# Attention over 16 head pairs: a new chunk's sums take the next bank of the ring of maxima's tiles, and the old sums' bank joins the ring behind them

## Chip, cores and metric

The kernel runs on one core of a Trainium2 chip. The metric is the device time of one execution in microseconds (us); the median of three runs is given, beside the time of one execution that the hardware profiler recorded.

## The reference

Two layers, each an attention-like block and a feed-forward block, each followed by a residual sum and a layer norm. The change lies in the first block, a causal differential attention over 2048 rows of 512 channels with 16 heads, each head a pair of softmaxes:

```python
q = (x @ Wq).reshape(b, t, 2 * H, HD).transpose(0, 2, 1, 3) * scaling     # H = 16, HD = 16, t = 2048
k = (x @ Wk).reshape(b, t, 2 * H, HD).transpose(0, 2, 1, 3)
v = (x @ Wv).reshape(b, t, H, 2 * HD).transpose(0, 2, 1, 3)
scores = jnp.einsum('bhqd,bhkd->bhqk', q, k)
aw = jax.nn.softmax((scores + causal).astype(jnp.float32), axis=-1)
aw = aw.reshape(b, H, 2, t, t)
aw = aw[:, :, 0] - lam * aw[:, :, 1]
attn = jnp.einsum('bhqk,bhkd->bhqd', aw, v)
```

A per-head RMS norm and the output product follow; then routed experts, a selective-scan block and a gated feed-forward block, none of which the change touches.

## The kernel before

`attention` (L347) is one stage of the program. It works through 16 head pairs (`p`, `PAIRS`), and in each through 40 units (`units`, L360): four chunks `c` of 512 queries, and in chunk `c` the key blocks `j` of 128 keys up to the diagonal, so 4, 8, 12 and 16 units. The last unit of a chunk is in `ends` (L363: units 3, 11, 23, 39). The last four units of a chunk lie on the diagonal and are 512, 384, 256 and 128 queries wide (`width`).

Softmax needs each row's maximum first. The maxima of a pair are found one pair ahead, from 40 tiles of scores (`tiles`, L361), 128 queries by up to 512 keys, each for the two softmaxes `s`. `step_tiles` (L373) says which tile goes with which unit: from unit 33 on the first tiles of the pair after next, before it the rest of the next pair's; in the first pair 40 tiles go into 33 units, so some units have two; the last pair has no tiles at all.

The order of the work is written out by hand per engine, and semaphores join the engines. In a step (one unit) TensorE does, in this order (L603 to L622): wait for the exponentials of this unit (`exped`), `scores` for the unit two ahead (`LEAD` = 2; L560, into one of two double banks `prob_scores`), `max_scores` for one tile (two matmuls, L552), at unit 34 the turn of the maxima (`turn_maxima`, L599), then `times_v` (L583), the product of the unit's exponentials with V. `times_v` adds up in the bank `times_v` (`po`, L438) over the units of a chunk; a ones column in V gives the sums. One step after a chunk's last unit, `turn_out` (L592) transposes the finished sums. ScalarE takes the exponentials (L628), and after the exponential of the unit two behind a chunk's end it copies the sums out of `po` into `outT` (L662), which frees `po` (`po_free`). VectorE takes the maxima of the tiles (L684, L681 on the diagonal), copies the turned maxima (L698), and `combine`s the turned sums into the output (L704 to L714). GpSimd masks the diagonal blocks of the exponentials (L482).

Eight banks of PSUM are in use: four for `prob_scores`, one for `po`, and three for a ring (`ring`, `RING` = 3, L436). The tiles of maxima, the turned maxima and the turned sums all go through the ring, in the order in which `place` (L385 to L397) numbers them; number `n` takes bank `n % 3`. VectorE increments `emptied` once for each, in the same order. `await_ring(n)` (L539) makes TensorE wait until number `n - 3` has been emptied. For a tile's two numbers there is one wait, that of the second (L549). Before the first unit of a chunk `times_v` waits for ScalarE's copy of the previous chunk (L576 to L578); `turn_out` waits for its ring bank and for the same copy (L589, L590). There are 63 such changes of chunk: units 0, 4, 12 and 24 of every pair but for the first unit of all.

With several waits ahead of one instruction, the first rides on the instruction and the others stand before it as rows of their own (EVENT_SEMAPHORE).

Of the kernel before, what the change touches and what calls it, by code (L numbers as in the profile page):

```python
# [2 lines left out]

# [3 lines left out]
F32 = mybir.dt.float32  # L7
# [3 lines left out]
ACT = mybir.ActivationFunctionType  # L11
# [3 lines left out]
P = 128  # L15
# [4 lines left out]
CHUNK = 512  # L20
NCH = T // CHUNK
# [5 lines left out]
PAIRS = 16  # L27
# [319 lines left out]
def attention(nc, g, QD, KD, scan_w, next_w):  # L347
# [11 lines left out]
    LEAD, NPT, RING, NQK = 2, 4, 3, 3  # L359
    units = [(c, j) for c in range(NCH) for j in range(4 * c + 4)]  # L360
    tiles = [(i, c) for i in range(TT) for c in range(i // 4 + 1)]  # L361
    NU, NM = len(units), len(tiles)
# [22 lines left out]
    place = {}  # L385
# [10 lines left out]
                place["out", p, ends.index(u - 1)] = len(place)  # L396
    place["out", PAIRS - 1, NCH - 1] = len(place)  # L397

    SPLIT_AT = (15, 17, 26, 28, 30, 32)
    by_unit = {11: 2, 23: 4}  # L400
    Wg, WoT, norm_table, W_parts, Wo_parts = scan_w
# [15 lines left out]
    with ExitStack() as ctx:  # L417
# [15 lines left out]
        w_norm = sb("w_norm", [P, NT - N_IN, 2])  # L433
        w_in, w_out = [[g.sem(f"split_{n}{b}") for b in range(2)] for n in ("raw_in", "parts_out")]
        norm_in, w_scaled, w_high, w_low = (g.sem("split_" + n) for n in ("norm_in", "scaled", "high", "low"))
        ring = [ctx.enter_context(nc.psum_tensor(f"ring{i}", [P, CHUNK], F32)) for i in range(RING)]  # L436
        pb = [ctx.enter_context(nc.psum_tensor(f"prob_scores{i}", [P, 2, CHUNK], F32)) for i in range(2)]
        po = ctx.enter_context(nc.psum_tensor("times_v", [P, CHUNK], F32))  # L438
        setup, mp_clear = g.sem("at_setup"), g.sem("max_parts_clear")
        loaded, max_in = [[g.sem(f"{n}{b}") for b in range(NQK)] for n in ("at_loaded", "at_max_in")]  # L440
        filled, emptied = g.sem("ring_filled"), g.sem("ring_emptied")
# [17 lines left out]
        with nc.Block() as block:  # L459
# [74 lines left out]
            @block.tensor  # L534
            def _(pe):
                def slot(n):
                    return ring[n % RING]

                def await_ring(n):  # L539

                    if n >= RING:
                        pe.wait_ge(emptied, n - RING + 1)

                def max_scores(q, t):
                    i, c = tiles[t]
                    w = tile_width(t)
                    if t == 0 and q > 1:
                        pe.wait_ge(loaded[q % NQK], loads(q))
                    await_ring(place["max", q, t, 1])  # L549
                    for s in range(2):  # L550
                        rows = slice(64 * s, 64 * s + PARTS)
                        pe.matmul(slot(place["max", q, t, s])[:, 0:w], QS[q % NQK][rows, i * P:(i + 1) * P],  # L552
                                  KS[q % NQK][rows, c * CHUNK:c * CHUNK + w], start=True, stop=True).then_inc(filled, 1)

                def scores(b, u):
                    c, j = units[u]
                    w = width(u)
                    for s in range(2):
                        rows = slice(64 * s, 64 * s + FULL)
                        mm = pe.matmul(pb[u % 2][:, s, 0:w], KS[b][rows, j * P:(j + 1) * P],  # L560
                                       QS[b][rows, (c + 1) * CHUNK - w:(c + 1) * CHUNK], start=True, stop=True)
                    mm.then_inc(scored, 1)

                def times_v(p, u):

                    c, j = units[u]
                    w = width(u)
                    if u in diag:
                        pe.wait_ge(hidden, p * ND + diag.index(u) + 1)
                    else:  # L570
                        pe.wait_ge(exped, p * NU + u + 1)
                    if u == 0:
                        pe.wait_ge(v_staged, p + 1)
                        if p == 0:
                            pe.wait_ge(setup, 4)
                    if j == 0:  # L576
                        if p or c:
                            pe.wait_ge(po_free, p * NCH + c)  # L578
                    halves = 2 if w > 256 else 1
                    h = w // halves  # L580
                    for n in range(halves):
                        for s in range(2):
                            mm = pe.matmul(po[MV * s:MV * (s + 1), CHUNK - w + n * h:CHUNK - w + (n + 1) * h], VS[p % 2][:, j, :],  # L583
                                           PT[u % NPT][:, s, n * h:(n + 1) * h], start=(j == 0 and n == 0), stop=(j == 4 * c + 3))
                    mm.then_inc(pt_free, 1)

                def turn_out(p, c):
                    n = place["out", p, c]
                    await_ring(n)  # L589
                    pe.wait_ge(po_free, p * NCH + c + 1)  # L590
                    for k in range(4):
                        mm = pe.transpose(slot(n)[:, k * P:(k + 1) * P], OT[c % 2][:, k * P:(k + 1) * P], g.ident[:, :])  # L592
                    mm.then_inc(filled, 1)

                def turn_maxima(q):
                    n = place["turn", q]
                    await_ring(n)
                    pe.wait_ge(max_low, q)
                    pe.transpose(slot(n)[:, 0:P], mp[:, :].bitcast(F32), g.ident[:, :]).then_inc(filled, 1)  # L599

                for u in range(LEAD):
                    scores(0, u)
                for p in range(PAIRS):  # L603
                    for u in range(NU):
                        n = p * NU + u
                        to = p + (u + LEAD) // NU
                        if to < PAIRS:
                            if u + LEAD == NU:
                                pe.wait_ge(max_in[to % NQK], rows(to))

                            pe.wait_ge(exped, n + 1)
                            scores(to % NQK, (u + LEAD) % NU)
                        for q, t in step_tiles(p, u):
                            max_scores(q, t)
                        if u == TURN_AT and p + 1 < PAIRS:
                            turn_maxima(p + 1)
                        times_v(p, u)
                        if u == 0 and p:
                            turn_out(p - 1, NCH - 1)
                        if u - 1 in ends:  # L620
                            turn_out(p, ends.index(u - 1))
                turn_out(PAIRS - 1, NCH - 1)  # L622

            @block.scalar
            def _(act):
                def exp(u):
                    w = width(u)
                    act.activation(PT[u % NPT][:, :, 0:w], pb[u % 2][:, :, 0:w], ACT.Exp).then_inc(exped, 1)  # L628

                def split_high(k):  # L630
                    raw = w_raw[:, k % 2, :]
                    act.wait_ge(w_in[k % 2], 16 * (k // 2 + 1))
                    if k >= N_IN:
                        j = k - N_IN
                        if j == 0:
                            act.wait_ge(norm_in, 16)
                        act.activation(raw, raw, ACT.Copy, scale=w_norm[:, j, 1:2]).then_inc(w_scaled, 1)
                        act.wait_ge(w_scaled, j + 1)
                    if k >= 2:
                        act.wait_ge(w_out[k % 2], 32 * (k // 2))  # L640
                    act.activation(w_hi[:, k % 2, :], raw, ACT.Copy).then_inc(w_high, 1)  # L641

                for n in range(PAIRS * NU + LEAD):
                    if n < PAIRS * NU:
                        act.wait_ge(scored, n + 1)
                        if n >= NPT:
                            act.wait_ge(pt_free, n - NPT + 1)
                        exp(n % NU)
                        if n % NU in SPLIT_AT:
                            split_high(n // NU * len(SPLIT_AT) + SPLIT_AT.index(n % NU))  # L650
                        if n // NU == PAIRS - 1 and n % NU in UP_AT:
                            k = UP_AT.index(n % NU)
                            if k == 0:
                                act.wait_ge(next_in, 16 * len(next_w))

                                act.wait_ge(scored, (PAIRS - 1) * NU)
                            act.activation(up_hi[:, piece(k)], g.raw_up[:, piece(k)], ACT.Copy).then_inc(up_high, 1)
                    if n >= LEAD and (n - LEAD) % NU in ends:

                        c = ends.index((n - LEAD) % NU)  # L660
                        act.wait_ge(pt_free, n - LEAD + 1)
                        act.activation(OT[c % 2][:, :], po[:, :], ACT.Copy).then_inc(po_free, 1)  # L662
                act.wait_ge(rms_ready, 1)
                act.activation(g.ms[:, 0:NORMED, :], g.ms[:, 0:NORMED, :], ACT.Sqrt).then_inc(rms_root, 1)

            @block.vector
            def _(dve):
                def slot(n):
                    return ring[n % RING]

                def maxima(q, t):
                    i, c = tiles[t]
# [1973 lines left out]
```

## Time and profile before

| | us |
|---|---|
| median of three runs | 3516.53 |
| the three runs | 3509.52, 3516.53, 3518.81 |
| the profiled execution, its own time | 3512.04 |
| its span, first to last instruction | 3510.1 |
| the attention stage in it, from its first matmul to the copy of the last sums | about 165 to 1218 |
| TensorE busy in the span | 3358.2 (96%) |
| VectorE, ScalarE, GpSimd busy in the span | 2681.0, 2105.8, 882.1 |

The span starts with the first instruction and ends with the last; the 1.9 us beside it lie outside both. Between about 220 and 1150 us the attention stage repeats pair for pair (one every 65.43 us); before it stand the first pair and after it the last, which are different.

How rows are read: a timeline row gives start and length in us, engine, line, operation, tile written and read, shape, how many instructions are merged in it, and in brackets the engine's idle time before it and what ended that. Idle times under 0.15 us have no bracket. PEld rows are TensorE's weight loads.

### The profile page before, as it was taken

The numbers are of one execution on the slowest core, as the hardware profiler recorded it, in microseconds if no ns is written. First come the engines' busy times: TensorE is split into PE (matmuls) and PEld (weight loads), VectorE is DVE, ScalarE is ACT, GpSimd is POOL, SyncE is SP. The second block draws the span as 40 slices with busy tenths as digits, with TensorE's granted clock in tenths as the row PEclk, the third lists the DMA queues.
The fourth block names the chain that finished last, engine by engine and source line by source line (L and its number), as shares of the span: only waits on it lengthen the run. The fifth ranks groups of instructions, "written<-read, shape, count | busy, mean of one in ns | idle before, by whom it ended". The sixth has DMA issues, their size and how long they took to land. (4 is left out here: it accounts for less than half of the span.)

```text
span 3510.1 us, 58281 instructions
## 1 busy us (share of the span) xinstructions
PE 3358.2 (96%) x20672; PEld 2372.0 (68%) x20672; DVE 2681.0 (76%) x5226; ACT 2105.8 (60%) x3377; POOL 882.1 (25%) x819
## 2 busy tenths in 40 slices
PE   9899999999999898987999999999999999989998
PEld 7644444444444476766777777777777777768886
DVE  4577777777777484566999989999999899974444
ACT  3156666666666733444777777777777777763332
POOL 0012222222212300001344434444444334430000
PEclk9999999999999998998999999999999999999999
DMA  7333443443442311246666766677667866640100
GB/s 246 80 85 91 110 91 91 111 90 95 110 87 79 124 43 33 75 158 220 228 231 220 257 236 226 225 259 244 223 219 245 283 223 232 227 156 28 37 13 24
DMA packets 264224, 531.43 MB, mean 151 GB/s; under 512 B 32000, under 2 KB 54656, under 8 KB 260736
## 3 DMA queue, kind: packets, MB, share of 16 engines
q1 hardware_dynamic: 263936, 527.71, 47.6%
q8 instruction: 166, 2.72, 0.3%
q14 instruction: 122, 1.00, 0.1%
HBM read 430.60 MB, written 96.47 MB: 150 GB/s over the span
## 5 line engine op out<-in xcount | busy, mean ns | idle before, releaser
L628 ACT ACTIVATE probs<-prob_scores 128x1024 f32<-128x1024 f32 (+3 forms) x640 | 572.8, 896 | 379.8 <-PE prob_scores L560 372.2
L583 PE MATMUL times_v<-probs,VS 128*64 128x256 f32 (+2 forms) x4608 | 612.1, 382 | 17.5 <-ACT outT L662 12.7
L684 DVE TENSOR_REDUCE part_max<-ring 128x1 f32<-128x512 f32 x720 | 463.0, 686 | 112.6 <-PE ring L552 111.0
L49 PE MATMUL sc_pip<-QS,KS 128*128 128x512 f32 x1024 | 451.6, 441 | 11.6 <-PEq L2544 4.7
L583 PEld LDWEIGHTS times_v<-probs,VS 128*64 128x64 f32 x4608 | 279.5, 136 | 256.7 <-issue 161.4
L51 PE MATMUL sc_pip<-QS 128*128 128x512 f32 x1024 | 402.6, 393 | 0.0
L50 PE MATMUL sc_pip<-KS,QS 128*128 128x512 f32 x1024 | 400.8, 391 | 0.0
L1803 POOL TENSOR_TENSOR sc_xdd<-sc_xdt,sc_small 128x512 f32<-128x512 f32 x128 | 244.9, 1913 | 568.6 <-DVE sc_xdt L2056 568.6
L1965 ACT ACTIVATE sc_M<-sc_later,sc_small 128x128 f32<-128x128 f32 x1024 | 311.8, 389 | 0.0
L560 PE MATMUL prob_scores<-QS,KS 50*128 50x512 f32 (+3 forms) x1280 | 298.5, 463 | 3.7 <-PEq L142 1.9
L2047 DVE SCALAR_TENSOR_TENSOR masked_scores<-sc_xr,sc_chan,masked_scores 128x512 f32<-128x512 f32 x384 | 290.9, 758 | 13.6
L560 PEld LDWEIGHTS prob_scores<-QS,KS 50*128 50x128 f32 x1280 | 119.2, 183 | 216.2 <-ACT probs L628 118.1
L681 DVE CUSTOM_DVE_ANT_0 masked_scores<-ring,later_keys 128x128 f32<-128x128 f32 x480 | 216.4, 488 | 57.8 <-PE ring L552 55.0
L49 PEld LDWEIGHTS sc_pip<-QS,KS 128*128 128x128 f32 x1024 | 192.9, 188 | 83.8 <-issue 35.3
L552 PE MATMUL ring<-KS,QS 48*128 48x512 f32 (+3 forms) x1200 | 234.2, 386 | 14.4 <-DVE part_max L684 12.6
L1824 POOL TENSOR_TENSOR sc_ssq<-sc_ssq,sc_sq 128x512 f32<-128x512 f32 x112 | 163.9, 1463 | 297.4 <-ACT sc_sq L2003 297.4
L50 PEld LDWEIGHTS sc_pip<-KS,QS 128*128 128x128 f32 x1024 | 193.0, 188 | 67.2 <-issue 29.2
L51 PEld LDWEIGHTS sc_pip<-QS 128*128 128x128 f32 x1024 | 192.7, 188 | 42.5
L482 POOL TENSOR_SCALAR_AFFINE_SELECT probs<-probs 128x256 f32<-128x256 f32 x256 | 104.8, 410 | 445.9 <-ACT probs L628 445.9
L2093 DVE TENSOR_TENSOR sc_gl<-sc_gx,sc_gh 128x512 fp32r<-128x512 f32 x128 | 216.3, 1690 | 0.1
L1855 PE MATMUL sc_py<-sc_M,sc_xdt 128*64 128x128 f32 x2048 | 206.5, 280 | 7.1 <-DVE sc_M L2067 7.1
L489 POOL TENSOR_TENSOR w_lo<-w_raw,w_hi 128x512 fp32r<-128x512 f32 x96 | 122.8, 1279 | 359.6 <-ACT w_hi L641 359.6
(397 smaller groups left out, 7162.9 us busy)
## 6 DMA issues: line engine op xcount, KB each, us to landing
sc_later<-scan_acum SPq DMA_DIRECT2D x128, 512.0 KB, 4.8
sc_ce<-scan_expa SPq DMA_DIRECT2D x128, 512.0 KB, 5.4
QS<-scan_W_high SPq DMA_DIRECT2D x252, 256.0 KB, 2.8
KS<-scan_W_low SPq DMA_DIRECT2D x252, 256.0 KB, 3.4
sc_woh<-scan_Wo_high SPq DMA_DIRECT2D x128, 256.0 KB, 4.1
sc_wol<-scan_Wo_low SPq DMA_DIRECT2D x128, 256.0 KB, 4.8
w_raw<-in_Wg SPq DMA_DIRECT2D x64, 256.0 KB, 2.9
scan_W_high<-w_hi SPq DMA_DIRECT2D x64, 256.0 KB, 2.0
```

The lines of the kernel that those rows point to most:

```text
L49: pe.matmul(out, ll, rh, start=start, stop=False)
L50: pe.matmul(out, lh, rl, start=False, stop=False)
L51: return pe.matmul(out, lh, rh, start=False, stop=stop)
L552: pe.matmul(slot(place["max", q, t, s])[:, 0:w], QS[q % NQK][rows, i * P:(i + 1) * P], KS[q % NQK][rows, c * CHUNK:c * CHUNK + w], start=T ...
L560: mm = pe.matmul(pb[u % 2][:, s, 0:w], KS[b][rows, j * P:(j + 1) * P], QS[b][rows, (c + 1) * CHUNK - w:(c + 1) * CHUNK], start=True, stop= ...
L583: mm = pe.matmul(po[MV * s:MV * (s + 1), CHUNK - w + n * h:CHUNK - w + (n + 1) * h], VS[p % 2][:, j, :], PT[u % NPT][:, s, n * h:(n + 1) * ...
L628: act.activation(PT[u % NPT][:, :, 0:w], pb[u % 2][:, :, 0:w], ACT.Exp).then_inc(exped, 1)
L681: dve.tensor_tensor_reduce(out=masked_out[:, s, 0:w], in0=slot(n)[:, 0:w], in1=later[:, CHUNK - w:], scale=1.0, scalar=NEG, op0=ALU.add, o ...
L684: dve.tensor_reduce(to, slot(n)[:, 0:w], AX.X, ALU.max).then_inc(emptied, 1)
L1803: pool.tensor_tensor(xdd[t % 2][:, :, :], xdt[t % 2][:, :, :], bc(t, 1), ALU.mult).then_inc(xdd_made, 1)
L1965: act.activation(M[t % 2][:, h, :], later[t % 2][:, h, :], ACT.Relu, bias=small[b % 2][:, c, 3, h:h + 1], scale=-1.0).then_inc(relued, 1)
L2047: dve.scalar_tensor_tensor(out=to, in0=src, scalar=w, in1=to, op0=ALU.mult, op1=ALU.add).then_inc(conv if last else conv_step, 1)
```

## The change

The ring gets a fourth bank, which is at first the bank of the sums; the separate tensor `times_v` is gone, so eight banks are in use as before. A plan made at build time hands out the banks in the order of `place`. When the turned sums of a chunk come up, the next chunk's sums take the bank at the head of the ring (the one whose last holder is the oldest); the old sums' bank is put at the head instead, and the turned sums take it. `before[who]` keeps who held the bank last, and `await_ring` waits for that holder: for `emptied` where it was a tile or a turn, for `po_free` where it was sums. `times_v` waits for the holder of its new bank where it waited for ScalarE's copy. `max_scores` has a wait for each of a tile's two numbers where it had one.

```diff
+    bank_of, before, held = {}, {}, {}
+    ring_banks, sums_bank = deque(range(RING)), RING
+    kinds = {n: kind for kind, n in place.items()}
+
+    def take(who, bank):
+        bank_of[who], before[who], held[bank] = bank, held.get(bank), who
+
+    take(("sums", 0), sums_bank)
+    for n in range(len(place)):
+        if kinds[n][0] == "out":
+            m = kinds[n][1] * NCH + kinds[n][2] + 1
+            if m < PAIRS * NCH:
+                old, sums_bank = sums_bank, ring_banks.popleft()
+                take(("sums", m), sums_bank)
+                ring_banks.appendleft(old)
+            else:
+                ring_banks.appendleft(sums_bank)
+        ring_banks.append(ring_banks.popleft())
+        take(n, ring_banks[-1])
...
-        ring = [ctx.enter_context(nc.psum_tensor(f"ring{i}", [P, CHUNK], F32)) for i in range(RING)]
+        ring = [ctx.enter_context(nc.psum_tensor(f"ring{i}", [P, CHUNK], F32)) for i in range(RING + 1)]
...
-        po = ctx.enter_context(nc.psum_tensor("times_v", [P, CHUNK], F32))
...
                 def slot(n):
-                    return ring[n % RING]
+                    return ring[bank_of[n]]
 
                 def await_ring(n):
 
-                    if n >= RING:
-                        pe.wait_ge(emptied, n - RING + 1)
+                    old = before[n]
+                    if old is not None and old in kinds:
+                        pe.wait_ge(emptied, old + 1)
+                    elif old is not None:
+                        pe.wait_ge(po_free, old[1] + 1)
...
-                    await_ring(place["max", q, t, 1])
+                    for s in range(2):
+                        await_ring(place["max", q, t, s])
...
                     if j == 0:
-                        if p or c:
-                            pe.wait_ge(po_free, p * NCH + c)
+                        await_ring(("sums", p * NCH + c))
+                    po = ring[bank_of["sums", p * NCH + c]]
...
-                        act.activation(OT[c % 2][:, :], po[:, :], ACT.Copy).then_inc(po_free, 1)
+                        act.activation(OT[c % 2][:, :], ring[bank_of["sums", (n - LEAD) // NU * NCH + c]][:, :], ACT.Copy).then_inc(po_free, 1)
```

VectorE's `slot` changes as TensorE's does.

## Rows read from the trace of the kernel before

**Rows 1.** Busy time by stage: stretch, length, busy of each engine (instructions), PEclk.

```profile
220.00:1150.00 930.00, 909.14 (x6593) 451.86 (x6593) 719.83 (x1927) 591.74 (x736) 210.34 (x325) 1.00 0.39 97
```

**Rows 2.** TensorE's group of L583 between 220 and 1150: busy, mean ns, idle before.

```profile
L583 PE MATMUL times_v<-probs,VS 128*64 128x256 f32 (+1 forms) x4083 | 542.0, 381 | 10.1 <-ACT outT L662 8.9
```

**Rows 3.** Waits between 220 and 1150: us in total, times, longest.

```profile
DVE inv_sums L704 <- PE ring L592: 44.9, 56, 1.1
PEld ring L552 <- DVE part_max L684: 38.0, 101, 1.2
...
PE ring L552 <- DVE part_max L684: 9.5, 31, 0.8
PE times_v L583 <- ACT outT L662: 8.9, 42, 0.3
```

**Rows 4.** Who waited for ScalarE's copy of the sums, whole span: us, times.

```profile
  PE times_v L583: 12.7, 47
```

**Rows 5.** Timelines of three engines at unit 0 of the sixth pair.

```profile
506.20 0.59 ACT L662 ACTIVATE outT<-times_v 128x512 f32<-128x512 f32 x1
506.33 0.68 DVE L684 TENSOR_REDUCE part_max<-ring 128x1 f32<-128x512 f32 x1
506.94 1.08 PE L583 MATMUL times_v<-probs,VS 128*64 128x256 f32 x8
```

**Rows 6.** Timelines of two engines at unit 24 of the seventh pair.

```profile
610.62 0.68 DVE L684 TENSOR_REDUCE part_max<-ring 128x1 f32<-128x512 f32 x1
611.40 1.08 PE L583 MATMUL times_v<-probs,VS 128*64 128x256 f32 x8 [0.26 <-ACT outT L662]
```

**Rows 7.** Timeline at unit 4 of the sixth pair.

```profile
512.29 1.29 DVE L684 TENSOR_REDUCE part_max<-ring 128x1 f32<-128x512 f32 x2 [0.20 <-PE ring L552]
...
512.99 0.59 ACT L662 ACTIVATE outT<-times_v 128x512 f32<-128x512 f32 x1
...
513.72 1.08 PE L583 MATMUL times_v<-probs,VS 128*64 128x256 f32 x8 [0.19 <-ACT outT L662]
```

**Rows 8.** Timeline at unit 4 of the first pair, whose unit has two tiles.

```profile
178.56 1.29 DVE L684 TENSOR_REDUCE part_max<-ring 128x1 f32<-128x512 f32 x2
...
179.57 1.08 PE L583 MATMUL times_v<-probs,VS 128*64 128x256 f32 x8
```

**Rows 9.** Timeline of TensorE around unit 4 of the last pair.

```profile
1165.05 0.49 PE L560 MATMUL prob_scores<-QS,KS 50*128 50x512 f32 x2
1166.45 1.08 PE L583 MATMUL times_v<-probs,VS 128*64 128x256 f32 x8 [0.90 <-ACT outT L662]
...
1168.05 0.49 PE L560 MATMUL prob_scores<-QS,KS 50*128 50x512 f32 x2
1168.48 1.08 PE L583 MATMUL times_v<-probs,VS 128*64 128x256 f32 x8
```

**Rows 10.** Later waits of TensorE in the last pair, timeline.

```profile
1209.30 0.50 PE L560 MATMUL prob_scores<-QS,KS 50*128 50x512 f32 x2 [0.89 <-ACT probs L628]
...
1215.02 1.08 PE L583 MATMUL times_v<-probs,VS 128*64 128x256 f32 x8 [1.06 <-POOL probs L482]
```

**Rows 11.** Instructions of line 542: ns min/median/max, first and last start us.

```profile
L542 PEldq EVENT_SEMAPHORE  x14: 51/51/51, 234.3 to 1085.1; - x14
```

**Rows 12.** Timeline of TensorE at units 32 and 33 of the seventh pair.

```profile
625.33 0.50 PE L560 MATMUL prob_scores<-QS,KS 50*128 50x512 f32 x2
625.67 0.40 PE L552 MATMUL ring<-KS,QS 48*128 48x512 f32 x2
...
627.01 0.49 PE L560 MATMUL prob_scores<-QS,KS 50*128 50x512 f32 x2
627.35 0.23 PE L552 MATMUL ring<-KS,QS 48*128 48x128 f32 x2
```

**Rows 13.** Timelines of VectorE and weight loads at unit 12 of the sixth pair.

```profile
525.04 0.69 DVE L684 TENSOR_REDUCE part_max<-ring 128x1 f32<-128x512 f32 x1 [0.46 <-PE ring L552]
...
525.79 0.19 PEld L552 LDWEIGHTS ring<-KS,QS 48*128 48x128 f32 x2 [0.29 <-DVE part_max L684]
```

More of the change, by code:

```diff
@@ L1 @@
 import math
+from collections import deque
 from contextlib import ExitStack
@@ L668, in slot @@
                 def slot(n):
-                    return ring[n % RING]
+                    return ring[bank_of[n]]
                 def maxima(q, t):
```

## The prediction

> **What bounds the kernel now.** I read the busy time by stage first. In the stretch in which the attention stage repeats, TensorE is busy 909.1 of 930.0 us at the full granted clock (1.00, the 2.4 GHz level), VectorE 719.8, ScalarE 591.7 [rows 1]. So TensorE sets the time there, and only some 21 us of its idle time can be had. The view of its groups and that of the waits say where they lie: 10.1 us ahead of `times_v` (L583), of which 8.9 us in 42 waits end with ScalarE's copy of the sums (L662) [rows 2, 3], and 9.5 us in 31 waits ahead of the tiles of maxima (L552), which end with VectorE's maxima [rows 3]. The 42 are three in each of 14 pairs, units 4, 12 and 24; at unit 0 the wait is under 0.15 us and so in no list. Over the whole stage the copy ends 47 waits with 12.7 us [rows 4]. That is all that this change addresses, 0.36% of the profiled execution.
>
> **What takes the copy's place.** The new sums take the bank at the head of the ring. In `place` the turned sums come right behind the tile of the same unit, so the three banks of the ring were last held by this tile's two numbers and by the second number of the tile before. The head is the last of these, number n - 3 where n is the turned sums. That is the very number that `turn_out` waits for before the change; now `times_v` waits for it, ahead of the unit's eight products instead of behind them. For all other numbers the bank's last holder stays n - 3, as with three banks in turn, and `turn_out` waits for the copy, as it did already. So the change comes to this: at 63 changes of chunk `times_v` waits for VectorE's maximum of the second half of the previous unit's tile instead of for ScalarE's copy. Which of the two ends later is read from the timelines of one pair. From the end of the copy to `times_v` pass 0.14 to 0.15 us [rows 5, 7]; the wait on VectorE has the same form (a row of its own ahead of the weight load), so I give it 0.15 us too.
>
> Unit 0: the copy ends at 506.79, the maximum at 507.01; `times_v` started at 506.94 and will start at 507.16, 0.22 us later [rows 5]. Unit 24: the maximum ends at 611.30, so 611.45 against 611.40, 0.05 us later [rows 6]. Unit 4: maximum and copy both end at 513.58, so nothing moves [rows 7]; unit 12 repeats this pattern. The reason is one: ahead of a change of chunk come the short units of the diagonal, VectorE has two 512-wide maxima (0.68 us each) for each of them and falls behind, so the bank at the ring's head is given up as late as the copy is done. What is queued behind the new wait on TensorE is the unit's products, the turned sums and the next unit's scores. VectorE's `combine` hangs on the turned sums and is idle until they come, 44.9 us in 56 waits [rows 3], so it moves along with TensorE and nothing catches the delay. Pairs 2 to 15 (14 pairs): 14 x (0.22 + 0.05) = **+3.8 us**.
>
> First pair: its unit 4 has two tiles, and the number waited for is the second half of the first one; its maximum ends at 179.85, so `times_v` starts at 180.00 instead of 179.57, +0.43 us [rows 8]. Its units 12 and 24 I put at 0.05 and 0.25, like the lower and the upper of the pairs behind: **+0.7 us** in all (bounds 0, where a later wait on VectorE in that pair takes it up, and 0.7).
>
> Last pair: there are no tiles, so the ring's head is long free, and the copy's wait goes without a new one. Scores at 1165.05, `times_v` at 1166.45, where without a wait it follows 0.43 us after the scores (1168.05, 1168.48): 0.97 us gained [rows 9], of which 0.90 is shown as idle. `turn_out` follows a unit's products about 1.0 us behind their start, and by then the copy is done. Units 12 and 24 repeat that, unit 0 has narrower scores and some 0.1 less: 3 x 0.97 + 0.88 = **-3.8 us**. What is late next there are two waits of 0.89 and 1.06 us, on ScalarE's exponentials and on GpSimd's masks, which come behind a chain of weight splits and DMA [rows 10]. That chain starts from exponentials that follow TensorE's scores, so I let it move along; the other bound is 0, if it keeps its times.
>
> **The second wait of each tile.** `max_scores` has two waits on `emptied` where it had one: 600 more rows on TensorE's queue (15 pairs x 40 tiles). Such a row is 51 ns long, and line 542 has 14 of them already, where the tile also waits for the pair's load [rows 11]. There the tile's matmul follows the scores by 0.34 us (627.01 to 627.35), and one unit earlier, without such a row, by 0.34 us too (625.33 to 625.67) [rows 12]: the queue reads it while TensorE is still at work on the scores. Where the ring is free in time I cost it at nothing, then. Where TensorE stands at this wait it is different: the first of several waits rides on the instruction, and the second, which here is the later one, gets the row of its own. A weight load with the wait on itself starts 0.06 us after VectorE's end (525.73 to 525.79 [rows 13]); by the row of its own it takes the 0.15 us of above, 0.09 more. The Trainium skill, Perfetto Trace Analysis, Identifying Dependency Chains, says that such rows may be put in ahead of an instruction that waits on several engines; the 14 rows agree, and whether two waits on one semaphore become two rows no row here shows. The tiles that hold up TensorE are the 31 of the waits, and with the first pair some 35: 35 x 0.09 = **+3.2 us**. Bounds: 0, if both waits are merged into one, and 0.09 x 113 = 10.2, if every weight load that waited for VectorE counts (101 in that stretch [rows 3] and a dozen ahead of it). I take the 35, since the other weight loads wait while TensorE still has the scores to do.
>
> Sum: 3.8 + 0.7 - 3.8 + 3.2 = **+3.9 us**, on the profiled execution's own 3512.04 us 3515.9 us. The median of the runs is 4.5 us above that execution, which gives 3520.4; the runs reach from 3509.5 to 3518.8. I take the middle, **3518 us**.
>
> **Rivals.** (a) *The copy overlaps and nothing replaces it.* If the bank that the sums get were free in time, the waits on the copy would go: 12.7 us, 14 x 0.08 at unit 0 and the last pair's remainder of 0.3, some 14 us, and 3502 us. Against it stand the ends of VectorE's maxima in rows 5 to 8. For it: those are one pair's rows, and a change of 0.2 us in the order of TensorE and VectorE could let VectorE catch up. The Trainium skill, Perfetto Trace Analysis, Optimizing Tensor Performance, has a rule to this effect, that independent groups of matmuls should rotate through PSUM banks so that the evacuation of one overlaps the next; by it alone the gain would be these 14 us, and in the last pair the trace agrees with it (0.97 us of a wait with nothing behind), in the others the rotation ends at a bank that is still being read.
>
> (b) *The second wait is not covered.* Each of the 600 rows holds up TensorE's queue for its 51 ns: +30.6 us, and with the other terms 3549 us. It decides from 17 ns on average, above which the kernel is slower by over 0.3%. For it: TensorE has nearly no idle time in which to lose them. Against it: rows 12.
>
> (c) *Nothing at all*: the new wait ends when the old one did at every unit, and the last pair's chain keeps its times. Then 3516.5 us; it lies in the forecast's own range.
>
> **How the numbers follow.** About 0.3% (10.5 us) is what a measurement of this kernel can tell from no change. Forecast with its bounds and (c): 0.87; its sum lies between -0.9 us (0.15 a little less, the second waits merged, the first pair's part taken up) and +14 us (all bounds on the upper side), so some 0.04 of it is slower by over 0.3%. (a) 0.06, of which 0.05 is faster by over 0.3%. (b) 0.07, slower. So faster 0.05, same 0.84, slower 0.11. The range runs from 3508 us (the lowest run, less 1) to 3529 us (3516.5 with the upper bound, 12 us, where the pairs do not all come together); it leaves out (a), (b) and little of the forecast.
>
> **What would show it.** Right, if ahead of L583 the waits on ScalarE's copy are gone and waits on VectorE's maximum (L684) of 0.2 to 0.5 us stand in their place, three or four in a pair; if `turn_out` follows as before; if the stage's repeating part gets 4 to 7 us longer and the last pair some 3.8 us shorter; if line 542 has some 600 rows of 51 ns. Wrong, if the waits on L684 ahead of L583 are absent or shorter than the copy's (then (a)), or if the tile's matmul follows the scores by more than 0.34 us in units where nothing waits (then (b)).

## The result, and the profile after

The changed kernel takes 3525.58 us (median of 14 runs, 3520.45 to 3534.39), the kernel before 3518.22 us (median of 14, with the three of above): a ratio of 1.0022, with a 95% interval from 1.0015 to 1.003. It is slower by some 7.7 us (5.3 to 10.6; 7.4 by the medians), and under the 0.3% of the forecast's classes. The profiled execution took 3527.77 us, its span 3525.9 us. Of the 15.7 us that it is longer than the profiled execution before, 10.6 lie in the attention stage and 4.9 behind it, where nothing was changed (2292.3 us before, 2297.2 now; 2292 to 2302 in the 13 profiles below).

TensorE's groups in the changed kernel, between 225 and 1160 us, the same 14 pairs (columns as in [rows 2]); `times_v` is now L610 and writes into the ring, the tiles of maxima are L579:

```profile
L610 PE MATMUL ring<-probs,VS 128*64 128x256 f32 (+1 forms) x4072 | 540.3, 381 | 8.6 <-DVE part_max L711 6.0
...
L579 PE MATMUL ring<-KS,QS 48*128 48x512 f32 (+3 forms) x1132 | 221.9, 384 | 15.9 <-DVE part_max L711 13.1
```

And the waits in that stretch (us in total, times, longest):

```profile
DVE inv_sums L731 <- PE ring L619: 45.9, 56, 1.1
PEld ring L579 <- DVE part_max L711: 42.4, 101, 1.3
...
PE ring L579 <- DVE part_max L711: 13.1, 44, 0.9
...
PE ring L610 <- DVE part_max L711: 6.0, 28, 0.2
```

No wait ahead of the products ends with ScalarE's copy any more; 6.0 us in 28 waits, two in a pair, end with VectorE's maximum (L711, L684 before) in its place [rows 2, 3]. The idle time ahead of the tiles grew from 9.5 us in 31 waits to 13.1 us in 44. VectorE waits for the turned sums as before, 45.9 us against 44.9.

Unit 0 of the sixth pair in the changed kernel, timelines of ScalarE, VectorE and TensorE put together:

```profile
514.48 0.59 ACT L689 ACTIVATE outT<-ring 128x512 f32<-128x512 f32 x1
514.61 0.68 DVE L711 TENSOR_REDUCE part_max<-ring 128x1 f32<-128x512 f32 x1
514.84 0.39 PE L579 MATMUL ring<-KS,QS 48*128 48x256 f32 x2 [0.19 <-DVE part_max L711]
515.44 1.08 PE L610 MATMUL ring<-probs,VS 128*64 128x256 f32 x8 [0.21 <-DVE part_max L711]
```

The copy ends at 515.07, VectorE's maximum at 515.29, and the products start 0.15 us behind the later one. Before, they started 0.15 us behind the copy [rows 5]. That is the 0.22 us of the forecast.

Where the time went I read from the starts of the products of every unit, the changed kernel's against those of before; each step of the difference is a cost at that unit. In the seventh pair (and in all 14 alike, to 0.02 us) the steps are: unit 0 +0.22, unit 2 +0.09, unit 4 +0.01, unit 6 +0.09, unit 14 +0.10, unit 23 +0.09, unit 24 +0.02, the rest -0.04. Together a pair takes 66.00 us instead of 65.43. In the last pair: unit 0 -0.83, units 4, 12 and 24 -0.96 each, unit 31 +1.22, unit 33 -0.75.

The last pair's unit 4 in the changed kernel, to be laid beside [rows 9]: the products follow the scores by 0.44 us with no wait.

```profile
1178.30 0.51 PE L587 MATMUL prob_scores<-QS,KS 50*128 50x512 f32 x2
1178.74 1.08 PE L610 MATMUL ring<-probs,VS 128*64 128x256 f32 x8
1179.75 0.66 PE L619 MATMUL ring<-ident,outT 128*128 128x128 f32 x4
```

Later in that pair, TensorE and ScalarE:

```profile
1214.68 0.72 ACT L664 ACTIVATE w_raw<-w_raw,w_norm 128x512 f32<-128x512 f32 x1 [1.21 <-DMA w_raw<-in_WoT]
...
1217.02 0.50 PE L587 MATMUL prob_scores<-QS,KS 50*128 50x512 f32 x2 [1.15 <-ACT probs L655]
...
1225.85 1.08 PE L610 MATMUL ring<-probs,VS 128*64 128x256 f32 x8 [1.06 <-POOL probs L505]
```

ScalarE now waits 1.21 us for a weight's DMA, and that comes back to TensorE as 1.15 us ahead of a unit's scores; of it 0.75 us is had back at the wait that stood at 1209.30 before [rows 10]. Behind that wait, too, stood a weight's DMA, one split later:

```profile
1206.95 0.72 ACT L637 ACTIVATE w_raw<-w_raw,w_norm 128x512 f32<-128x512 f32 x1 [0.97 <-DMA w_raw<-in_WoT]
```

So this wait was there before the change, and now comes one split earlier and is longer.

The first pair took 79.2 us from its unit 1 to the second pair's, against 73.3. Most of that goes with the clock. Between 175 and 188 us, after the stage's start (columns: stretch, length, busy of PE, PEld, DVE, ACT, POOL, PEclk, DMA), before:

```profile
175.00:188.00 13.00, 12.22 (x90) 5.99 (x87) 9.40 (x31) 6.92 (x8) 1.22 (x3) 1.00 0.67 82
```

and in the changed kernel:

```profile
175.00:188.00 13.00, 12.00 (x52) 5.58 (x49) 6.75 (x23) 4.70 (x5) 0.05 (x1) 0.51 0.66 82
```

The granted clock is 0.51, nearly all of it at the lower level (1.2 GHz), where it had risen to 2.4 GHz before. Whether the change does that is one of the questions below.

### The profile page after: what moved, and what is told of

Its sections match the earlier page's. It is cut to its first block and busy times, and to the rows that moved or that the text cites. A ratio compares the mean times of both kernels' runs of the same rounds, so it can differ in the third digit from the quotient of the medians.

```text
span 3525.9 us, 58865 instructions
## 1 busy us (share of the span) xinstructions
PE 3368.6 (96%) x20672; PEld 2380.6 (68%) x20672; DVE 2680.6 (76%) x5226; ACT 2106.6 (60%) x3377; POOL 884.1 (25%) x819
## 5 line engine op out<-in xcount | busy, mean ns | idle before, releaser
L610 PE MATMUL ring<-probs,VS 128*64 128x256 f32 (+2 forms) x4608 | 614.6, 383 | 12.7 <-DVE part_max L711 6.2
L711 DVE TENSOR_REDUCE part_max<-ring 128x1 f32<-128x512 f32 x720 | 463.5, 686 | 118.2 <-PE ring L579 114.9
L610 PEld LDWEIGHTS ring<-probs,VS 128*64 128x64 f32 x4608 | 280.1, 136 | 250.8 <-issue 158.3
L579 PE MATMUL ring<-KS,QS 48*128 48x512 f32 (+3 forms) x1200 | 236.7, 387 | 19.9 <-DVE part_max L711 16.5
```

Source lines behind the costliest of these rows:

```text
L711: dve.tensor_reduce(to, slot(n)[:, 0:w], AX.X, ALU.max).then_inc(emptied, 1)
```

## Experiments

The theory: the change costs 0.22 us per pair because VectorE's maximum ends later than the copy at unit 0, and 0.35 us because the later of a tile's two waits now stands in a row of its own; it gains in the last pair, where no tiles are. The rivals: the banks themselves cost, or each of the 600 rows does. One pair is taken from unit 1 of the seventh to unit 1 of the eighth (starts of the products), the first pair likewise from its own unit 1 to the second's, and the last from its unit 1 to the last product of the stage (its unit 0 counts in the one ahead). Where a clock is given below, it is that of 175 to 188 us.

| kernel | one pair, us | first pair | last pair |
|---|---|---|---|
| before | 65.43 | 73.31 | 55.09 |
| changed | 66.00 | 79.19 | 52.68 |
| changed, again | 65.97 | 77.38 | 52.69 |
| second wait alone | 65.78 | 79.30 | 54.23 |
| changed, one wait | 65.63 | 74.03 | 52.76 |
| changed, waits reversed | 65.63 | 74.22 | 52.49 |
| banks change in the last pair alone | 65.41 | 73.51 | 52.61 |
| short maxima, old bank | 65.41 | 78.00 | 55.22 |
| short maxima, changing banks | 63.91 | 79.16 | 52.88 |
| narrow tiles, old bank | 65.98 | 77.06 | 54.93 |
| narrow tiles, changing banks | 63.34 | 78.78 | 52.92 |
| turn later | 64.34 | 76.32 | 52.29 |
| narrow tiles, changing banks, turn later | 62.47 | 74.05 | 51.77 |

The pair given stands for pairs 2 to 11, most of which agree to 0.1 us. In pairs 12 to 14 the short maxima with changing banks take 62.8 us, and the narrow tiles with changing banks 62.8 to 62.9; with the turn later as well, pairs 11 to 14 take 62.7 to 63.1. In the last pair ScalarE's wait for a weight's DMA varies between profiles: with one bank it is 0.97 us before, none with the second wait alone (whose last pair is 0.9 us shorter), 0.79 and 1.09 us in the other two; with changing banks the longest is 0.29 to 1.34 us.

**The second wait alone.**

```diff
-                    await_ring(place["max", q, t, 1])
+                    for s in range(2):
+                        await_ring(place["max", q, t, s])
```

> The kernel before with one part of the change alone: two waits ahead of each tile of maxima instead of one, the banks as before. Theory (the later of the two waits stands in a row of its own and releases the tile 0.09 us later wherever TensorE stands at it): the repeating pair grows from 65.43 us by four times 0.09 to about 65.78 us, with steps of 0.09 at units 2, 6, 14 and 23 and none at units 0, 4, 12 and 24. Rival (the cost comes from the banks, not from the wait rows): the pair stays at 65.43 us.

Measured: 65.78 us, with steps of +0.09, +0.08, +0.10 and +0.09 at units 2, 6, 14 and 23 (unit 24 takes 0.09 off, unit 26 puts it on again). The banks have no part in this 0.35 us.

**One wait, changing banks** (the edit of above undone in the changed kernel).

> The changed kernel with one wait ahead of each tile, that of its second number, as before the change; the banks as changed. Theory (0.22 us per pair from VectorE's maximum at unit 0, the rest of the 0.57 us from the second waits): the pair takes 65.43 + 0.22 = 65.65 us, and the whole kernel comes to within some 1 us of the kernel before, 5 us under the changed one. Rival (all of the growth comes from the banks): the pair stays at 66.00 us.

Measured: 65.63 us; +0.22 at unit 0, +0.05 at unit 24, -0.05 at unit 26. The ratio to the kernel before is 1.0006 (0.9996 to 1.0016), so nothing that can be told from no change. Waits between 400 and 1100 us:

```profile
PE ring L609 <- DVE part_max L710: 10.5, 42, 0.3
PE ring L578 <- DVE part_max L710: 5.2, 21, 0.4
```

With one wait, 42 waits of 0.25 us ahead of the products (L609 here) end with VectorE; the kernel before had 31 waits with 6.6 us on the copy in that stretch.

**The two waits reversed.**

```diff
-                    for s in range(2):
+                    for s in (1, 0):
                         await_ring(place["max", q, t, s])
```

> The changed kernel with the two waits of a tile in the other order: the later-ending one first, so that it rides on the weight load and the one that has long ended gets the row of its own. The number of rows is the same. Theory (what costs is the later release where TensorE stands at the wait): the pair takes 65.65 us, as with one wait. Rival (each of the some 600 rows costs time of the queue): the pair stays at 66.00 us.

Measured: 65.63 us, the same as with one wait. So the rows by their number cost nothing; it is which of the two waits stands in the row. In the changed kernel there are 661 such rows (L566, the new chunks' waits among them), as with the waits reversed; with one wait there are 77:

```profile
L566 PEldq EVENT_SEMAPHORE  x661: 51/51/51, 175.0 to 1204.9; - x166
```

One tile at unit 14 of the sixth pair shows the release. Changed kernel, VectorE's end of the tile before and TensorE's weight load:

```profile
538.52 0.08 DVE L708 DVE_READ_ACCUMULATOR2_ANT part_max<- 128x1 f32 x1
...
538.72 0.21 PEld L579 LDWEIGHTS ring<-KS,QS 48*128 48x128 f32 x2 [0.15 <-DVE part_max L708]
...
539.18 0.65 PE L610 MATMUL ring<-probs,VS 128*64 128x256 f32 x4
```

and the same in the kernel before:

```profile
529.84 0.08 DVE L681 DVE_READ_ACCUMULATOR2_ANT part_max<- 128x1 f32 x1
...
529.98 0.19 PEld L552 LDWEIGHTS ring<-KS,QS 48*128 48x128 f32 x2
...
530.41 0.87 PE L583 MATMUL times_v<-probs,VS 128*64 128x256 f32 x6
```

VectorE's end to the weight load: 0.12 us (538.60 to 538.72) with the row, 0.06 us (529.92 to 529.98) with the wait on the load. The tile's two loads then take 0.21 instead of 0.19 us, and the unit's products start 0.58 us behind VectorE's end instead of 0.49 (539.18, 530.41). That is the step of 0.09.

**Banks change in the last pair alone** (one wait a tile).

```diff
-            if m < PAIRS * NCH:
+            if m < (PAIRS - 1) * NCH:
+                take(("sums", m), sums_bank)
+            elif m < PAIRS * NCH:
```

> The sums change banks in the last pair alone, where no tiles are in the ring; in the other pairs they keep their bank and wait for the copy as before, with one wait a tile. Theory: the pair takes 65.43 us as before, and the last pair is shorter by 3 to 4 us, four steps of 0.84 to 0.97 us at units 0, 4, 12 and 24, of which some 0.5 us is given back around unit 31, where the weight splits hold up ScalarE. Rival (the last pair's end is set by the chain of splits and DMA): the last pair ends no earlier than before.

Measured: 65.41 us a pair; the last pair has the steps -0.84, -0.97, -0.96, -0.96, then +1.15 at unit 31 and -0.75 at unit 33, 3.3 us in all. The gain of the change is all in the pair without tiles. One execution took 3516.45 us, which tells nothing against the 3512.96 to 3523.0 of the kernel before beside it.

**VectorE early, first by leaving work out.** The maximum of the tile at a chunk's last unit reads 64 of 512 keys, in the kernel before and in the changed one (with one wait):

```diff
-                            dve.tensor_reduce(to, slot(n)[:, 0:w], AX.X, ALU.max).then_inc(emptied, 1)
+                            dve.tensor_reduce(to, slot(n)[:, 0:w // 8 if q > 1 and t in (6, 10, 18, 30) else w], AX.X, ALU.max).then_inc(emptied, 1)
```

> The kernel before, but VectorE's maximum of the tile at each chunk's last unit (tiles 6, 10, 18 and 30 of a pair, from the third pair's tiles on) reads 64 of its 512 keys, so the row maxima leave out 448 keys there. VectorE is some 1.1 us earlier at each change of chunk. Theory: the copy still ends the wait ahead of the new chunk's products, so those waits stay; the pair only loses the waits of the tiles ahead of it (units 0, 4, 12, 24, then the stalls behind), down to some 65.0 us.

> The changed kernel with one wait a tile, and VectorE's maxima shortened in the same way (64 of 512 keys at tiles 6, 10, 18 and 30). Theory (in the changed kernel VectorE's maximum holds back the new chunk's products): the bank is free in time, the waits ahead of the new chunk's products go, and the pair is shorter than that of the kernel before with the same shortening by 0.5 to 1.0 us. Rival (changing banks costs time by itself, or the products are held by something else): no shorter than that one.

Measured: 65.41 us with the old bank, no shorter than before (I had expected some 65.0), and 63.91 us with changing banks. TensorE's waits between 400 and 1100 us, old bank:

```profile
PE times_v L583 <- ACT outT L662: 19.0, 42, 0.5
...
PE ring L552 <- DVE part_max L684: 5.8, 21, 0.4
```

and changing banks:

```profile
PE ring L578 <- DVE part_max L710: 9.3, 19, 0.9
```

With the old bank, the time that VectorE's earlier end frees is lost to the copy at once: 19.0 us against 6.6 in the same stretch with full maxima. With changing banks no wait of 0.15 us or more stands ahead of the products; the steps in the seventh pair are -0.51, -0.49, -0.49 and -0.58 at units 0, 4, 12 and 24, and +0.57 at unit 26, where the tile then waits for VectorE (in the twelfth pair -0.58 there). This is what the forecast's rival (a) described, under the condition that it named.

**VectorE early, without leaving work out.** The 40 tiles of a pair in another order: the 256-wide and the 128-wide ones of the diagonal at the last two units of each chunk.

```diff
+    narrow = [[(4 * a + k, a) for a in range(NCH)] for k in (0, 1)]
+    tiles = [t for t in tiles if t not in narrow[0] + narrow[1]]
+    for n, at in enumerate((6, 10, 18, 30)):
+        tiles.insert(at - 1, narrow[1][n])
+        tiles.insert(at, narrow[0][n])
```

> The changed kernel with one wait a tile and the tiles of maxima in another order: the 256-wide and 128-wide ones on the diagonal stand at the last two units of each chunk, so that VectorE is done early at a change of chunk without leaving any work out. Theory (VectorE's maximum holds back the new chunk's products, and the change of banks gains once it does not): the pair falls from 65.63 us by about the 1.5 to 2 us that the shortened maxima gave. Rival (that gain came from the work left out): VectorE has as much to do in the whole pair as before, the stalls move to other units and the pair stays above 65 us.

> The kernel before (one bank for the sums) with the tiles in the order of the narrow-tiles run. Theory (the copy holds back the new chunk's products as soon as nothing else does, and only the change of banks takes that away): the pair stays near 65.4 us (64.9 to 65.6), 1.5 to 2.5 us above the 63.34 us of the same order with changing banks. Rival (the order of the tiles alone makes the gain): the pair falls to some 63.3 us here too.

Measured: 63.34 us with changing banks and one wait, 65.98 us with the old bank, which is more than I had expected (up to 65.6). TensorE's share and waits between 400 and 1100 us, changing banks:

```profile
400.00:1100.00 700.00, 694.66 (x5149) 345.40 (x5145) 560.92 (x1503) 461.50 (x576) 164.00 (x255) 1.00 0.39 99
```

```profile
PE ring L583 <- DVE part_max L715: 4.8, 19, 0.3
```

and the old bank:

```profile
400.00:1100.00 700.00, 669.54 (x4931) 334.44 (x4930) 539.43 (x1436) 443.08 (x550) 157.33 (x242) 1.00 0.39 98
```

```profile
PE times_v L588 <- ACT outT L667: 24.3, 41, 0.6
```

With one bank the copy now holds the products 0.59 us at each of 41 changes of chunk, and the pair is 0.55 us longer than in the kernel before. Once the sums change banks it is 2.6 us shorter than that, and 2.1 us shorter than in the kernel before. One execution took 3490.36 us, against a median of 3518.38 for the kernel before beside it.

**The turn later.** At a change of chunk VectorE also stands idle ahead of the turned sums, 0.8 us on average (44.9 us in 56 waits [rows 3]). The sums are now turned one unit later and ahead of that unit's products (the banks change in the last pair alone, one wait):

```diff
-                        times_v(p, u)
-                        if u == 0 and p:
+                        if u == 1 and p:
                             turn_out(p - 1, NCH - 1)
-                        if u - 1 in ends:
-                            turn_out(p, ends.index(u - 1))
+                        if u - 2 in ends:
+                            turn_out(p, ends.index(u - 2))
+                        times_v(p, u)
```

`place` and VectorE's `combine` move likewise.

> Sums change banks in the last pair alone, one wait a tile, and beside that the turn of a finished chunk's sums stands one unit later and ahead of that unit's products with V, on TensorE and VectorE alike. Theory: VectorE's idle time of 0.6 to 1.1 us ahead of its work on the turned sums goes, so it falls behind less and the stalls of 0.2 to 0.3 us ahead of the tiles two units behind a change of chunk go: the pair from 65.43 to some 64.6 us, the last pair shorter by 3 us, and the kernel faster than before by some 12 to 15 us (0.4%). Rival (the turn now waits on VectorE ahead of the products, in the place of the stalls): the pair stays at 65.4 us or grows, and only the 3 us of the last pair are gained.

Measured: 64.34 us a pair, and a ratio of 0.9951 to the kernel before (0.9937 to 0.9965), 17 us. What waits of TensorE are left between 400 and 1100 us:

```profile
PE ring L611 <- ACT outT L690: 4.8, 21, 0.3
...
PE ring L580 <- DVE part_max L709: 0.3, 1, 0.3
```

The waits of TensorE ahead of the tiles have gone from 6.0 to 0.3 us, and VectorE's on the turned sums (34.1 us before in that stretch) are no longer in the list. The copy's remain.

**Both together.** Narrow tiles, the turn later, and banks that change in all pairs; the old sums' bank joins the head of the ring as soon as the new sums have theirs, which is now one unit ahead of the turn. A tile waits for its second number alone, unless the bank of its first held sums before:

```diff
+            c, j = units[u]
+            if j == 0:
+                old, sums_bank = sums_bank, ring_banks.popleft()
+                take(("sums", p * NCH + c), sums_bank)
+                if old is not None:
+                    ring_banks.appendleft(old)
```

> The same order of the tiles and the change of banks in all pairs, with the later turn of the sums (one unit later, ahead of the products). Theory: both gains add, since one takes away VectorE's idle time ahead of the turned sums and the other its lag at the end of a chunk: the pair some 62.5 to 63.5 us, the kernel 25 to 40 us faster than before. Rival (VectorE is late somewhere in the pair whatever the order): the pair about 64.3 us, as with the later turn alone.

Measured: 62.47 us a pair; 3474.77 us (median of 4), a ratio of 0.9877 (0.986 to 0.9893): 43 us faster than the kernel before, somewhat more than I had expected. TensorE is shown busy for 699.07 of the 700 us between 400 and 1100 us, and two short waits are left:

```profile
400.00:1100.00 700.00, 699.07 (x5203) 347.61 (x5203) 566.49 (x1516) 465.69 (x583) 164.21 (x258) 1.00 0.39 99
```

```profile
PE prob_scores L603 <- DMA QS<-neg_max_turned: 0.5, 1, 0.5
PE prob_scores L603 <- ACT probs L671: 0.2, 1, 0.2
```

How much of this is the change of banks isn't known: narrow tiles and a later turn with one bank were not run.

**The first pair's clock.** In the changed kernel and with the second wait alone, the two kernels with the later wait in a row, the first pair took 79 us; that made the rows a suspect.

> The changed kernel once more, for the first pair. In the changed kernel and in the one with the second waits alone the clock stayed at half for 20.48 us at the start of this stage and the first pair took 79.2 to 79.3 us; in the others it was 6.83 us and 73.3 to 74.2 us. If the second waits cause it, the first pair takes some 79 us again. If it is when the low clock begins against the start of the stage (0.5 us behind it in those two, 1.6 to 2.1 us in the others), the first pair takes some 74.5 us where it begins late, and 79 us where it begins early.

Measured: 77.38 us in this second profile of the changed kernel, whose clock between 175 and 188 us is neither the one nor the other:

```profile
175.00:188.00 13.00, 11.81 (x72) 5.60 (x68) 8.09 (x27) 6.31 (x7) 0.72 (x2) 0.82 0.57 69
```

The kernel before with the short maxima settles half of it, since its first pair is the kernel before's to the instruction up to unit 38 or so; it took 78.00 us:

```profile
175.00:188.00 13.00, 12.22 (x54) 5.47 (x52) 6.56 (x23) 4.70 (x5) 0.00 (x0) 0.51 0.67 82
```

So the low clock there needs nothing of the change. In all 13 profiles the first pair's time goes with how long after the stage's first matmul the clock had fallen: 0.35 to 0.67 us in the five that took 78 us and more, 0.76 to 1.25 us in the three with 76 to 77.4 us, 1.62 to 2.15 us in the five with 73 to 74.2 us. The two go together; no run shows which of them, or what third thing, is the cause. Whether the changed kernel falls in the early case more often than the kernel before stays open: there are too few profiles of each.

## Why the prediction was right, and where it was off

The sum was +3.9 us and the forecast 3518 us (1.5 us above the median known then); the change is +7.4 us by the medians. Direction of the sum, class and range held, and its size was half. The range of 21 us is wide beside a change of 7.4, so that it held says little; the steps say more:

- *VectorE's maximum takes the copy's place.* Right, at the unit and in size: +0.22 us at unit 0, 14 times; nothing at units 4 and 12. At unit 24 it is +0.05 as forecast with one wait, and +0.02 in the changed kernel, where unit 23 has paid 0.09 already. That nothing catches the delay holds for unit 0 alone: with one wait the 0.05 us of unit 24 is given back at unit 26. So the 14 pairs lose 14 x 0.22 = 3.1 us by it, not 3.8. Of the waits of 0.2 to 0.5 us, three or four in a pair, the kernel with one wait has four; the changed kernel has two, because at units 4 and 12 the tile ahead of the products now starts 0.08 us later and their wait shrinks from 0.19 to 0.09 us.
- *The first pair, +0.7 us.* With one wait and the clock risen it is 0.7 to 0.9 us, of which 0.22 belongs to the second pair's unit 0 by the way it is taken; so 0.5 to 0.7. By units (one wait) it is +0.43 at unit 4 and +0.05 at unit 12, as worked out; the +0.27 of unit 24 is given back at unit 26. The clock's 5 us in the profiled execution were not among the terms, and need not be put down to the change.
- *The last pair, -3.8 us.* The gain at its four units is 3.72 us as worked out; 0.47 us came back at units 31 and 33. The step that failed is that the chain of splits and DMA moves along: one weight's DMA did not, and ScalarE waited 1.21 us for it, where it had waited 0.97 us one split later. That is -3.25 us, in this profile; the wait varies, as said above.
- *The second wait, +3.2 us.* The mechanism was right, and the 0.09 us too (0.08 to 0.10 at each place); the number of places was not. I took the 31 waits in which TensorE is shown idle, two in a pair (units 2 and 26). The four that cost in each pair are at units 2, 6, 14 and 23; unit 26 costs nothing in the changed kernel, and units 6, 14 and 23 show no idle time of TensorE in the kernel before. There the weight load has waited 0.08 to 0.16 us for VectorE, but the matmul had just enough cover. 14 x 0.35 = 4.9 us, and it is this term that was mis-sized; the upper bound of 10.2 us had it inside.

With 14 x 0.57 = 8.0, -3.25 and 0.5 to 1 for the first pair the terms come to some 5.5 us, at the lower end of the measured 5.3 to 10.6; with the first pair at the low clock, as in the profiled execution, to 10.6 us, the upper end. The runs lie between, and how many of them have which first pair isn't known; so some 2 of the 7.4 us are put down to no step.

Rival (b) is refuted by the reversed waits (661 rows against 77, and 65.63 us a pair with either). Rival (a) was rightly put low for this kernel, and its condition was rightly named; but its price of 14 us was too small. Once VectorE is early the tile ahead starts early too, the copy's wait grows from 0.2 to 0.6 us, and the change of banks is worth 2.6 us a pair.

Too low as well was the reading that only the 21 us of shown idle time can be had in the 14 pairs. With narrow tiles, the later turn and changing banks they are some 40 us shorter (2.96 us in the seventh pair). From the busy shares I estimate 64.0 us of busy TensorE in a pair before (909.14 of 930 us [rows 1], of 65.43) and 62.4 with them (699.07 of 700, of 62.47), for the same matmuls. So about half of the gain had stood in the rows as busy time.

The Trainium skill's rule that groups of matmuls rotate through PSUM banks (Perfetto Trace Analysis, Optimizing Tensor Performance, Matmuls) agrees with the narrow-tiles runs, 63.34 against 65.98 us a pair, and not with this change as it stands: 66.00 against 65.43 us. What decides is whether the next bank's reader is done.

## What to carry to other kernels

Before a buffer is rotated, compare two ends in the timeline: that of the reader which is waited for now, and that of the reader whose bank comes next; the second one is the new wait, and where it ends 0.0 to 0.2 us later, as here, the change is worth nothing until that reader is made early. Where two waits stand ahead of one instruction on TensorE and the second in the program is the one that ends late, turn them round or drop the one that the other implies. A weight load that waits with its matmul just covered is a place with no reserve, though no idle time is shown.

## What the runs showed of the hardware that I had not expected

The release of a waiting weight load by VectorE takes 0.06 us with the wait on the load and 0.12 us through a row of its own; the products behind the tile moved by 0.09 us. The row's own 51 ns cost nothing in some 580 places (661 rows less 77) where its wait was the one that ends first.

The first pair of this stage, with the same instructions, took 73.3 us in one profile and 78.0 us in another (the kernel before, and the same with short maxima); what differs in the rows is the granted clock, 1.00 or 0.51 between 175 and 188 us.
